# Seven products for eight in every matrix product of a transformer-like layer, with operand sets that stay in SBUF

## What was changed

The program becomes one block. Every matrix product is cut into jobs of 256 output rows by a contraction of 2048, and each job into two groups of 1024 tokens (`n`, 256 groups in all). In a group the 2x2 blocks of weights (128 rows x 1024) and of activations (1024 x 512 tokens) are combined so that seven block products of eight matmuls each give the four result blocks (`STEPS`). The products share six PSUM banks: VectorE and ScalarE combine them in six steps (`s_w`, `s_v`, `s_q`, `s_r`, `s_c11`, `s_c22`, and the copy `s_m3`), and some products add onto a bank that still holds an earlier one. The seven activation operands of 2048 tokens stay in SBUF (`bset`, 14 MB) and are replaced at six changes of the contraction by loads (`load_b`) and sums on VectorE (`BUILD`). The seven weight operands of a job are made by ScalarE casts (`wcast`) and five GpSimd sums per half (`wsum`). The host lays the weights out transposed in job order, in float32, and also gives x transposed, so no weight is transposed on TensorE. While tokens are normalized, token tiles lie in the room of operands that are filled later. The transforms of z, of y and of the down weights are single matmuls between the products (`side`); the down weights alone are cast to bf16 by their loads. The down product is split in four parts of its contraction; partial sums go through DRAM in float32 (`acc`). In the last part the final product and sum follow each group, and the output is stored transposed.

```diff
-TC = 512
-NTC = T // TC
-NDT = D // 128
-NIT = II // 64
-CH = 256
-NCH = T // CH
-FTC = 256
-NFT = T // FTC
...
+STEPS = [(0, 3, 0, True), (1, 4, 1, True), (2, 2, 2, True), (3, 1, 0, False),
+         (4, 0, 1, False), (5, 6, 2, False), (6, 5, 3, True)]
+BUILT = {0: 2, 1: 4, 2: 6, 5: 8, 6: 10}
+WSUMS = [(2, 0, 3, False), (3, 0, 1, False), (4, 2, 3, False), (5, 1, 3, True), (6, 2, 0, True)]
...
+FIRST = [0, 24, 88, 96, 104, 112, 120, 128]
+NJ = 128
+NQ = 2 * NJ
+J_UG, J_WO, J_D = 24, 88, 96
+FIRST_QUAD = {2 * FIRST[f]: f for f in range(1, 7)}
...
+def job(n):
+    return 2 * (n // 4) + n % 2
+def half_of(n):
+    return n % 4 // 2
+def last_quad(j):
+    return 4 * (j // 2) + 2 + j % 2
+def kind(n):
+    j = job(n)
+    if j < J_UG:
+        return "kvq"[j % 3]
+    if j < J_WO:
+        return "gu"[(j - J_UG) % 2]
+    return "o" if j < J_D else "d"
+def part(n):
+    return (job(n) - J_D) // 8
 
 
...
+def side_plan():
+    plan = {}
+    for i in range(64):
+        plan[(4 + i // 2, (1, 4)[i % 2])] = ("z1", i)
+        plan[(13 + i // 2, (2, 5)[i % 2])] = ("z2", i)
+    h = 0
+    for n in range(2 * J_UG, 2 * J_WO):
+        if kind(n) == "u":
+            for s in (1, 2, 4, 5):
+                plan[(n + 1, s)] = ("h1", h)
+                h += 1
+    for j in range(J_D, NJ):
+        n = 4 * (j // 2) - 3 + 2 * (j % 2)
+        for i, (m, s) in enumerate([(n, 0), (n, 1), (n, 2), (n, 3), (n, 5), (n, 6), (n + 1, 0), (n + 1, 1)]):
+            plan[(m, s)] = ("s2", 8 * (j - J_D) + i)
+    return plan
...
+        bset = sb("bset", [128, 7 * 8192], BF16)
+        b5d = bset[:].rearrange("p (b h k t) -> p b h k t", b=7, h=2, k=8)
+        wring = [sb(f"wring{i}", [128, 7 * 1024], BF16) for i in range(2)]
+        raw = [sb(f"raw{i}", [128, 2048], F32) for i in range(2)]
+        stg = sb("stg", [128, 6 * 512], F32)
+        mw = [stg[:, i * 512:(i + 1) * 512] for i in range(2)]
+        vr = [stg[:, (2 + i) * 512:(3 + i) * 512] for i in range(2)]
+        qb = [stg[:, (4 + i) * 512:(5 + i) * 512] for i in range(2)]
...
+            def store_acc(n):
+                if part(n) == 0:
+                    e.wait_ge(s_c11.h, n + 1)
+                    e.wait_ge(s_c22.h, n + 1)
+                else:
+                    e.wait_ge(s_pa.h, 2 * PACC[n] + 2)
+                wait_done(e, 12, n)
+                wait_done(e, 21, n)
+                e.dma_start(acc_d[n % 16], prev[n % 2]).then_inc(s_pst[n % 2].h, 16)
+            def load_acc(n):
+                if part(n - 2) < 3:
+                    e.wait_ge(s_pst[n % 2].h, 16 * PREV_STORES[n - 2])
+                if part(n) < 3:
+                    e.dma_start(prev[n % 2], acc_d[n % 16]).then_inc(s_pl[n % 2].h, 16)
+                    return
+                for t, (p, o) in enumerate(FINAL):
+                    if part(n - 2) == 3:
+                        e.wait_ge(s_po[n % 2][t].h, 16 * (fin(n - 2) // 2 + 1))
+                    e.dma_start(prev[n % 2][:, o:o + 512], acc_d[n % 16][:, o:o + 512]).then_inc(s_pt[n % 2][t].h, 16)
...
+            def load_fin(n, t):
+                p, o = FINAL[t]
+                if fin(n) >= 1:
+                    e.wait_ge(s_fo.h, 4 * (fin(n) - 1) + t + 1)
+                elif t == 0:
+                    for i in range(2):
+                        e.wait_ge(s_ss[i].h, 16 * 8)
+                e.dma_start(xl[:, o:o + 512], place(xT_d, n, p)).then_inc(s_fl[t].h, 16)
+                e.dma_start(sl[:, o:o + 512], place(s_d, n, p)).then_inc(s_fl[t].h, 16)
+            def store_out(n, t):
+                p, o = FINAL[t]
+                e.wait_ge(s_fo.h, 4 * fin(n) + t + 1)
+                e.dma_start(place(out_d, n, p), prev[n % 2][:, o:o + 512]).then_inc(s_po[n % 2][t].h, 16)
...
+            def load_b(f, h):
+                last = 2 * FIRST[f] - 3 + 2 * h
+                if f <= 2:
+                    src = lambda c, half: (z_d if f == 1 else ctx_d)[h, c, half]
+                else:
+                    src = lambda c, half: y_d[h, c][:, (f - 3) * 8192 + half * 4096:(f - 3) * 8192 + (half + 1) * 4096]
+                for b, half, c, step in ((1, 1, 1, 3), (0, 0, 0, 4), (6, 1, 0, 5), (5, 0, 1, 6)):
+                    e.wait_ge(s_mm.h, 7 * last + step + 1)
+                    e.dma_start(b5d[:, b, h].rearrange("p k t -> p (k t)"), src(c, half)).then_inc(s_bl[(b, h)].h, 16)
...
+            def wsum(j, u):
+                if j >= NJ:
+                    return
+                if j < J_D:
+                    e.wait_ge(s_raw[u].h, 16 * (j + 1))
+                else:
+                    e.wait_ge(s_s2e.h, 8 * (j - J_D) + 4 * u + 4)
+                for w, a, b, sub in WSUMS:
+                    if j >= 2 and u == 0:
+                        e.wait_ge(s_mm.h, 7 * last_quad(j - 2) + w + 1)
+                    s_ws.inc(e.tensor_tensor(wring[j % 2][:, w * 1024 + u * 512:w * 1024 + (u + 1) * 512],
+                                             raw[u][:, a * 512:(a + 1) * 512], raw[u][:, b * 512:(b + 1) * 512],
+                                             op=ALU.subtract if sub else ALU.add))
...
+            def accumulate(n):
+                if n < 0 or kind(n) != "d" or part(n) == 0:
+                    return
+                for p, src, done_, o in ((11, qb, s_c11, 0), (22, vr, s_c22, 1536)):
+                    wait_prev(e, n, p)
+                    e.wait_ge(done_.h, n + 1)
+                    dst = prev[n % 2][:, o:o + 512]
+                    s_pa.inc(e.tensor_tensor(dst, dst, src[n % 2], op=ALU.add))
...
+            for n in range(NQ):
+                j, h = job(n), half_of(n)
+                for s, (w, b, role, first) in enumerate(STEPS):
+                    if h == 0 and s == 0:
+                        e.wait_ge(s_wc.h, 4 * (j + 1))
+                    elif h == 0 and s >= 2:
+                        e.wait_ge(s_ws.h, 10 * j + 5 + s - 1)
+                    if n in (0, 2):
+                        if s == 0:
+                            e.wait_ge(s_b0.h, 4 * (h + 1))
+                        elif s <= 2:
+                            e.wait_ge(s_b2.h, 8 * (h + 1) + s - 2)
+                        elif s >= 5:
+                            e.wait_ge(s_b0e.h, 4 * h + 2 * (s - 4))
+                    elif n - 2 * h in FIRST_QUAD and s in BUILT:
+                        e.wait_ge(s_bb.h, 20 * (FIRST_QUAD[n - 2 * h] - 1) + 10 * h + BUILT[s])
+                    if s == 0:
+                        if n >= 2:
+                            e.wait_ge(s_c11.h, n - 1)
+                    elif s == 1 and n >= 2:
+                        e.wait_ge(s_c22.h, n - 1)
+                    elif s == 2 and n >= 1:
+                        e.wait_ge(s_q.h, n)
+                        wait_done(e, 12, n - 1)
+                    elif s == 3:
+                        e.wait_ge(s_m3.h, n + 1)
+                    elif s == 4:
+                        e.wait_ge(s_w.h, n + 1)
+                    elif s == 5:
+                        e.wait_ge(s_v.h, n + 1)
+                    elif s == 6 and n >= 1:
+                        e.wait_ge(s_r.h, n)
+                        wait_done(e, 21, n - 1)
+                    for k in range(8):
+                        ins = e.matmul(bank(n, role)[:], wring[j % 2][:, w * 1024 + k * 128:w * 1024 + (k + 1) * 128],
+                                       b5d[:, b, h, k, :], start=(first and k == 0), stop=(k == 7),
+                                       skip_group_check=not first)
+                    s_mm.inc(ins)
+                    side(n, s)
...
+            def wcast(j, u):
+                if j >= NJ:
+                    return
+                if j < J_D:
+                    e.wait_ge(s_raw[u].h, 16 * (j + 1))
+                else:
+                    e.wait_ge(s_s2e.h, 8 * (j - J_D) + 4 * u + 4)
+                if j >= 2:
+                    e.wait_ge(s_mm.h, 7 * last_quad(j - 2) + 2)
+                for w, b in ((0, 0), (1, 3)):
+                    s_wc.inc(e.copy(wring[j % 2][:, w * 1024 + u * 512:w * 1024 + (u + 1) * 512],
+                                    raw[u][:, b * 512:(b + 1) * 512]))
...
+            BUILD = {(-2, 3): (0, 0), (-2, 4): (0, 1), (-2, 5): (0, 2), (-2, 6): (0, 3),
+                     (-1, 2): (0, 4), (-1, 3): (0, 5), (-1, 4): (0, 6), (-1, 5): (0, 7),
+                     (0, 2): (0, 8), (0, 3): (0, 9), (0, 5): (1, 0), (0, 6): (1, 1),
+                     (1, 2): (1, 2), (1, 3): (1, 3), (1, 4): (1, 4), (1, 5): (1, 5),
+                     (2, 1): (1, 6), (2, 2): (1, 7), (2, 3): (1, 8), (2, 4): (1, 9)}
+            BSUMS = ((3, 5, 1, ALU.subtract), (4, 6, 0, ALU.subtract), (2, 0, 1, ALU.add), (6, 6, 1, ALU.add),
+                     (5, 5, 0, ALU.add))
...
+            def scan(half, c):
+                o = half * 2048 + c * 512
+                tile = f16[:, o:o + 1024]
+                e.wait_ge(s_pv.h, s_pv.n)
+                if c > 0:
+                    e.wait_ge(s_scan.h, s_scan.n)
```

(130 more changed lines are left out.)

1587 lines of the change are left out of this document (640 added, 947 removed).

## The program it belongs to

```python
xn = layernorm(x)                                   # x: 8 x 2048 tokens x 2048
q, k, v = xn @ Wq.T + bq, xn @ Wk.T + bk, xn @ Wv.T + bv
kv_sum = cumsum((elu(k) + 1) * v, axis=tokens)
s = ((elu(q) + 1) * kv_sum * 128**-0.5) @ Wo.T + bo
z = fwht(xn * SU_ug) / 64                           # Hadamard transform over 2048
up   = z @ W_up.T   * (Wscale_ug[:8192] * 64)       # W_up, W_gate: 8192 x 2048
gate = z @ W_gate.T * (Wscale_ug[8192:] * 64)
y = fwht(silu(gate) * up * SU_dp) / 64              # Hadamard transform over 8192
g = silu(y @ W_down.T * (Wscale_dp * 64))           # W_down: 2048 x 8192
out = x + s * g
```

## Where the time went without the edit

| what | value |
| --- | --- |
| runs, us | 4637.47, 5366.10, 4959.23 |
| median, us | 4959.23 |
| profiled execution, its own time, us | 4634.7 |
| its span in the trace, us | 4632.3 |
| mean granted TensorE clock, share of full speed | 0.952 |
| PE busy, us (share) | 4058.1 (88%) |
| PE weight loads, us (share) | 2410.7 (52%) |
| VectorE busy, us (share) | 957.2 (21%) |
| ScalarE busy, us (share) | 1240.6 (27%) |
| GpSimd busy, us (share) | 236.5 (5%) |
| DMA moved, MB; mean rate | 356.85; 77 GB/s |

### One profiled run, no edit

One profiled execution on the slowest core, in us unless ns is written; L12 is line 12 of the kernel. 1 busy time (PEld: TensorE's weight loads), 2 busy tenths in 40 slices (PEclk: granted clock), 3 DMA queues, 4 the chain that ended last, 5 costly groups with the idle time before them and its releaser, 6 DMA issues. The chain is left out here.

```text
span 4632.3 us, 65556 instructions; the slowest of 8 cores (4610.9 to 4632.9 us)
## 1 busy us (share of the span) xinstructions
PE 4058.1 (88%) x26630; PEld 2410.7 (52%) x26630; DVE 957.2 (21%) x1946; ACT 1240.6 (27%) x1824; POOL 236.5 (5%) x438
## 2 busy tenths in 40 slices
PE   2899999759699999999999999998679995699952
PEld 2444444334344444444444444444468884588841
DVE  6477787802100010010001001000000000000003
ACT  2333333220022222222222222222910006400002
POOL 0000000011100000000000000000000000000010
PEclk9999999969899999999999999999989998899975
DMA  4322222052332222222222222221743216433348
GB/s 148 68 61 51 60 55 46 23 122 74 99 65 55 54 47 55 51 55 55 51 50 54 51 55 55 48 53 41 133 116 83 83 47 111 113 83 83 83 154 286
DMA packets 242532, 356.85 MB, mean 77 GB/s; under 512 B 45296, under 2 KB 192960, under 8 KB 233920
## 3 DMA queue, kind: packets, MB, share of 16 engines
q0 software_dynamic: 41760, 176.19, 18.5%
q1 hardware_dynamic: 200480, 176.48, 12.5%
HBM read 402.96 MB, written 83.89 MB: 105 GB/s over the span
## 5 line engine op out<-in xcount | busy, mean ns | idle before, releaser
L923 PE MATMUL ps_dn<-yslab,wdTp 128*128 128x256 bf16 x8192 | 898.0, 273 | 38.6 <-DMA yslab<-y 38.6
L700 PE MATMUL ps_up<-z,wupT 128*128 128x512 bf16 x4096 | 927.6, 380 | 1.2 <-ACT wgT L746 1.2
L706 PE MATMUL ps_g<-z,wgT 128*128 128x512 bf16 x4096 | 925.8, 379 | 0.0
L923 PEld LDWEIGHTS ps_dn<-yslab,wdTp 128*128 128x128 bf16 x8192 | 803.1, 98 | 133.5 <-issue 39.1
L706 PEld LDWEIGHTS ps_g<-z,wgT 128*128 128x128 bf16 x4096 | 400.8, 98 | 483.3
L700 PEld LDWEIGHTS ps_up<-z,wupT 128*128 128x128 bf16 x4096 | 395.8, 98 | 456.1 <-issue 3.9
L778 DVE SCALAR_TENSOR_TENSOR u_t<-ps_up,usc,sg_t 128x512 bf16<-128x512 f32 x256 | 192.2, 751 | 1797.2 <-ACT sg_t L756 1797.2
L756 ACT ACTIVATE sg_t<-ps_g,gsc 128x512 f32<-128x512 f32 x256 | 176.4, 689 | 1411.4 <-PE ps_g L706 1411.4
L937 ACT ACTIVATE gst<-ps_dn,dsc 128x256 bf16<-128x256 f32 x128 | 60.9, 476 | 817.9 <-PE ps_dn L923 817.9
L1010 DVE TENSOR_TENSOR rT<-ssl,gsl 128x8192 bf16<-128x8192 bf16 x4 | 17.7, 4422 | 1259.3 <-DMA ssl<-s2d 1259.3
L389 PE MATMUL ps_q<-xnT,wT 128*128 128x512 bf16 x1024 | 237.6, 386 | 1.2 <-ACT wT L416 1.2
(11 more groups left out here) (94 smaller groups left out, 2571.1 us busy)
## 6 DMA issues: line engine op xcount, KB each, us to landing
yslab<-y SPq DMA_DIRECT2D x128, 512.0 KB, 7.2
xt<-x SPq DMA_DIRECT2D x32, 1024.0 KB, 7.0
wupn<-wup POOLq DMA_DIRECT2D x64, 512.0 KB, 5.0
wgn<-wg POOLq DMA_DIRECT2D x64, 512.0 KB, 7.0
y<-ystage SPq DMA_DIRECT2D x64, 512.0 KB, 2.9
wdn<-wd POOLq DMA_DIRECT2D x16, 2048.0 KB, 15.4
out<-onat POOLq DMA_DIRECT2D x16, 1024.0 KB, 11.0
wnat<-wq POOLq DMA_DIRECT2D x16, 512.0 KB, 5.9
```

The lines of the kernel that those rows point to most:

```text
L700: ins = e.matmul(ps_up[c % 2][:], wupT[j % 2][:, d * 128:(d + 1) * 128], z3[:, d, c * TC:(c + 1) * TC], start=(d == 0), stop=(d == NDT - 1))
L706: ins = e.matmul(ps_g[c % 2][:], wgT[j % 2][:, d * 128:(d + 1) * 128], z3[:, d, c * TC:(c + 1) * TC], start=(d == 0), stop=(d == NDT - 1))
L923: ins = e.matmul(ps_dn[et % 4][:], wdTp3[:, et, a2, :], yslab3[ts % 2][:, a2, :], start=(a2 == 0), stop=(a2 == 63))
```

## Forecast, written ahead of the run

TensorE was taken to bound the kernel: matmuls 3243 us, plus 40 (k, v, q), 50 (operand changes), 35 (last groups), 120 (head) and 10 (end) give 3498 us, with unpriced waits 3530 us; range 3420 to 3860 us.

## Timing with the edit

Faster: a run takes 20.7% less time than it did.

The new kernel takes 3684.5 us in the median of its runs, and the ratio to the kernel before is 0.793 (95% interval 0.789 to 0.797). Its profiled execution took 3694.7 us, span 3693.1 us on core 1, against 4634.7 and 4632.3 us. In a part of the executions of either kernel one die or both run at a lower granted TensorE clock and take some per cent longer; they are left out of the ratio.

A forecast was written before the change was run, and what follows sets the result against it.

The forecast's parts named there:

- Head and end: Head loads 16 MB of tokens and 4 MB of weights at 171 GB/s, about 120 us; the end costs 10 us.
- TensorE's rate would be kept: All matmuls: 512 columns take 0.2156 us as in the kernel before, so 15040 matmuls take 3243 us.
- six combinations fit beside 56 matmuls: Each group: added VectorE and ScalarE work fits beside some 12.6 us of matmuls; 40 us added for k, v, q.
- worst group, v: Group v: VectorE's combinations, four operations of 0.75 us and two half scans take 11.6 us, no operand in PSUM late.
- 18.5 us in every group: Strongest way to a slower kernel: GpSimd's sums and VectorE slow each other from 9.6 us, giving 4860 us; slower had 0.02.
- GpSimd's sums themselves: Each group: GpSimd has five sums whose price no row shows.
- changes of the operand set are cheap: Twelve half changes of the operand set, 4 MB each, add 50 us.
- the last 16 groups are bound by DMA: Last sixteen groups move some 4.5 MB each at 307 GB/s, 14.7 us per group, 35 us more in all.
- waits without a price: Whole kernel: some waits between engines that no row prices raise the sum from 3498 to 3530 us.

## Looking back

### Why the prediction was right, and where its terms were off

**The outcome and its main cause.** The kernel became 20.7% faster (ratio 0.793), within the forecast range of 3420 to 3860 us. The single value forecast, 3530 us, was 155 us too low. With the new program kept and the usual eight block products put back, it took 0.842 of the time before. So the larger part, about 730 of 960 us (0.158 x 4635), comes from the single resident program, and about 230 us from the seven products. By stretches, in us, on the slowest core of each trace; a stretch reaches from its first matmul to that of the next, so a border counts to the stretch before it:

| stretch | before | eight products, new program | seven products |
| --- | --- | --- | --- |
| head | 144 | 98 | 108 |
| k, v, q | 868 | 710 | 760 |
| up and gate | 1960 | 1826 | 1618 |
| output projection | 274 | 226 | 212 |
| down | 1242 | 1044 | 973 |
| end | 144 | 9 | 22 |

In the kernel before the head ends at the first product of q, and the transposes of the output weights count to k, v, q. Between the first two columns three things went, by the starts of the matmuls. The 4096 weight transposes of 128 columns are an estimated 221 us at the rate of 0.2156 us for 512; the host's layout of the weights replaced them. The pauses of TensorE between the first product and the end stage fell from about 370 to 35 us, half of the 370 in the down stages, where the weights were transposed and transformed before the product. Head and end fell from 288 to 107 us; in the end TensorE had little to do, at half the clock (0.50). How much of the pauses is due to the barriers, to the transposes or to the operands that stay in SBUF was not tried apart.

**That TensorE's rate would be kept: right.** The forecast had 0.2156 us for 512 columns from the up and gate stage before; in up and gate the new kernel streams 1392 matmuls in 300 us, 0.2155 us each, with VectorE, ScalarE and GpSimd all at work beside it. At 0.215 us the 15040 matmuls cost 3234 us of the 3693, where 3243 were forecast.

**That six combinations fit beside 56 matmuls: right in up and gate, not in k, v, q.** In up and gate 128 groups took 1618 us, 22 over their matmuls, and that only where the operands change. In k, v, q the forecast added 40 us to the matmuls, and it was 141 (an average group took 15.8 us): this is the term that was most off. Two causes were shown by taking them away; together they make about 90 of the 101 us above the forecast.

(1) The transform of z goes out to DRAM and comes back in 64 loads through one buffer, behind which TensorE waited 49 us. With the load made once these groups took 701 to 708 us in place of 744 to 760. The forecast had counted the side matmuls of z and put nothing for this wait. It comes with the faster groups: with eight products TensorE waited 4.1 us for the same reload.

(2) VectorE operations with two SBUF inputs are slowed down beside GpSimd's sums: 1146 ns against 743 for the same operation with one input in PSUM, and with GpSimd's sums cut to 8 columns both cost 743 to 744. The groups k, v, q then took 697 to 716 us. The Trainium skill, page "SBUF — State Buffer", section "Who interferes with whom", says that a VectorE instruction with two SBUF inputs contends with a GpSimd instruction that reads SBUF, and that one with at most one SBUF input, outside the two-port modes, does not; the pair of numbers agrees with it. The forecast priced all products from operations with a PSUM input, and the scans from a time when GpSimd was nearly idle (2.2 us for half a scan; measured 2765 ns, and 2321 with GpSimd's sums cut). So its worst group, v, needs an estimated 13.1 us of VectorE (six combinations of 0.69, two products of 0.74 and two of 0.96, two scans of 2.77), not the 11.6 of the forecast, beside about 12.9 us of matmuls (56 and, on average, four for z, at 0.215 us). The forecast named the conflict only as a way to 18.5 us in every group, which did not happen: the up and gate groups took 12.6 us.

With (1) and (2) both taken away, and at full clock, 663 to 669 us were measured, 44 to 50 over the matmuls. GpSimd's sums themselves, which the forecast left without a price, cost 1.38 us each, ten per job, 6.9 us per group, and fit.

The clock is no third cause of size. On six of the eight cores about 160 us near the start ran at 0.8125 of full speed, and the same matmuls took 30 us more there; but TensorE paused some 20 us less, and the first 12 groups took 187 us on cores with that stretch and 178 on one without.

**That changes of the operand set are cheap: half right.** Forecast 50 us for the twelve half changes; measured 103 over the matmuls (22 in up and gate, 81 in the output and down groups before the last 16). In these stretches the trace puts 25 us of TensorE's waits on the sums of the operand set on VectorE, 15 us on sums with reloaded partial results and 14 us on the down weights, which are transformed by side matmuls there. GpSimd has its part too: with its sums cut each of the first three parts of the down product took some 10 us less. How the rest divides was not tried.

**That the last 16 groups are bound by DMA: right in kind, too small.** Forecast 35 us over the matmuls, measured 85. The forecast divided 4.5 MB by the best rate seen before, 307 GB/s; the new kernel moved 220 GB/s there with the DMA engines busy 0.89 of the time. With a third of the traffic taken away (x and s loaded once) the share fell to 0.62 and the groups from 289 to about 256 us, so that 52 us remain that this traffic doesn't explain. What they are is open: VectorE's eight further operations per group (only argued), and the transform of the down weights, at which TensorE waited 36 us in the new kernel and 23 in that run (and 27 us in these groups with eight products).

**Head and end: right as a sum, by two errors that cancel.** 120 and 10 us were forecast, 108 and 22 measured. The head was priced as loads at 171 GB/s; it moved 225 GB/s with the DMA engines busy 0.70, and TensorE waited 52.6 us of it for ScalarE's copies of the transposed tokens, a step that the forecast did not price.

**What was not in the sum: the clock behind a pause.** A pause is a spacing of over 0.50 us between the starts of two matmuls. In the new kernel TensorE was granted half the clock (0.5, 1.2 GHz) for a while just behind the longer pauses, for the first time behind one of 6.4 us; matmuls then start 0.43 us apart. 222 us in 92 pauses brought 64 us of slower matmuls with them, which the forecast put at nothing. The kernel with eight products has 35 us of pauses and 10 of this, but 74 us for matmuls at 0.8125 of the clock against 31. The pauses and the half clock behind them are why the seven products, 2048 matmuls or 440 us shorter, came out only about 230 us faster.

The terms as measured give the time: 3234 + 141 + 103 + 85 + 130 = 3693 us. The forecast had 3243 + 40 + 50 + 35 + 130, and 32 us for waits without a price.

### What to carry to other kernels

Price a Strassen scheme by stretch: seven products save an eighth of the matmul time only where the added steps find every other engine with room. Here they saved about 208 us in the up and gate groups and lost about 45 us in the k, v, q groups, where VectorE also had scans and products and the transform of z was reloaded; eight products for that stretch alone would be the next thing to try, and so would a second buffer for the reload. Ask also what a single program with resident operands and weights laid out by the host gives by itself: here it was three quarters of the gain, and the host's work is not in the metric. Before a stretch is blamed on a lower clock, compare a core that did not have it: slower matmuls can be paid for by shorter pauses. When the work of a previously idle GpSimd grows, price VectorE's operations with two SBUF inputs anew.
